# New engine orders in the last two tiles of a fused attention and feed-forward kernel

**Profile.** How to read it: one execution, slowest core, us unless ns; L and a number is a source line. 1 busy time by engine, 2 the same in 40 slices (tenths; PEclk the granted TensorE clock), 3 DMA queues, 4 the chain that set the end, 5 groups by cost and what they waited for, 6 DMA issues and landing times.

```text
span 457.8 us, 7945 instructions
## 1 busy us (share of the span) xinstructions
PE 438.4 (96%) x2298; PEld 367.0 (80%) x2298; DVE 360.7 (79%) x1075; ACT 329.2 (72%) x597; POOL 216.3 (47%) x194
## 2 busy tenths in 40 slices
PE   7698999999999999999999999999999999999893
PEld 6576878888888888888888888888888888887682
DVE  5777897978879797888878787887878787887525
ACT  3557488677877877787787778778777778767662
POOL 2565154354726435472643547264454635344442
PEclk9979999999999999999999999999999999999998
DMA  8200000201010020101001010100101010100101
GB/s 290 90 1 24 1 24 1 69 4 46 24 47 23 3 66 0 46 23 46 23 23 45 0 46 23 46 23 33 36 0 46 25 47 1 47 0 1 47 0 49
DMA packets 20262, 15.88 MB, mean 35 GB/s; under 512 B 1040, under 2 KB 17808, under 8 KB 19984
## 3 DMA queue, kind: packets, MB, share of 16 engines
q1 hardware_dynamic: 19664, 15.21, 10.1%
q10 hardware_dynamic: 576, 0.41, 0.4%
HBM read 7.48 MB, written 4.19 MB: 26 GB/s over the span
## 4 chain that ended last, share of the span: by engine, by line
PE 86%; DVE 5%; ACT 3%; issue 2%; POOL 2%; DMA 1%; POOLq 0%; DVEq 0%; ACTq 0%
PE ps_h L1050 46%; PE ps_z L1050 18%; PE ps_att L1007 3%; PE ps_att L1018 3%; PE ps_att L1028 3%; PE ps_z L981 2%; PE ps_att L1020 2%; PE ps_z L992 2%; PE ps_att L999 2%; PE ps_att L981 1%; PE ps_z L1038 1%; DVE gate L737 1%; DVE h_a L745 1%; POOL rstd L315 1%; DVE ha_lo L665 1%
## 5 line engine op out<-in xcount | busy, mean ns | idle before, releaser
L482 ACT ACTIVATE h_g<-ps_h,scales 128x512 f32<-128x512 f32 x127 | 87.2, 687 | 54.5 <-PE ps_h L1050 54.1
L321 POOL TENSOR_TENSOR hc_lo<-h_g,hc_hi 128x512 fp32r<-128x512 f32 x47 | 60.5, 1287 | 99.1 <-ACT hc_hi L484 71.2
L1050 PE MATMUL ps_h<-hb_hi,w_hi 128*128 128x512 f32 (+1 forms) x256 | 101.9, 398 | 1.7 <-ACT hc_hi L484 1.7
L1050 PE MATMUL ps_h<-ha_lo,w_hi 128*128 128x512 f32 x256 | 100.5, 393 | 1.4 <-DVE ha_lo L665 0.8
L1050 PE MATMUL ps_h<-ha_hi,w_hi 128*128 128x512 f32 x256 | 101.6, 397 | 0.0
L1050 PE MATMUL ps_h<-hb_lo,w_hi 128*128 128x512 f32 (+1 forms) x256 | 99.4, 389 | 0.0
L315 POOL TENSOR_TENSOR rstd<-var_eps,neg_half 128x4 f32<-128x4 f32 x63 | 63.7, 1011 | 43.3 <-DVE var_eps L662 40.0
L665 DVE TENSOR_TENSOR ha_lo<-h_a,ha_hi 128x512 fp32r<-128x512 f32 x61 | 54.1, 887 | 18.3 <-ACT ha_hi L470 18.3
L321 POOL TENSOR_TENSOR hb_lo<-h_g,hb_hi 128x512 fp32r<-128x512 f32 x48 | 61.7, 1286 | 11.7 <-ACT hb_hi L484 11.7
L470 ACT ACTIVATE ha_hi<-h_a 128x512 fp32r<-128x512 f32 x64 | 40.6, 635 | 27.8 <-DVE h_a L745 27.8
L464 ACT ACTIVATE tanh_z<-ps_z,half_s 128x512 f32<-128x512 f32 x63 | 43.4, 689 | 20.4 <-PE ps_z L1050 20.4
(11 more groups left out here) (169 smaller groups left out, 757.2 us busy)
## 6 DMA issues: line engine op xcount, KB each, us to landing
x_in<-in_x SPq DMA_DIRECT2D x15, 256.0 KB, 2.8
x_late<-x SPq DMA_DIRECT2D x15, 256.0 KB, 2.4
out<-result SPq DMA_DIRECT2D x15, 256.0 KB, 2.6
w_raw<-in_ffn_w SPq DMA_DIRECT2D x2, 1024.0 KB, 8.7
w_raw<-in_ffn_w SPq DMA_DIRECT2D x1, 512.0 KB, 5.8
x_in<-in_x SPq DMA_DIRECT2D x2, 128.0 KB, 3.0
w_raw<-in_ffn_w SPq DMA_DIRECT2D x1, 256.0 KB, 9.9
out<-result SPq DMA_DIRECT2D x2, 128.0 KB, 2.6
```

The costliest lines, as they stand in the source:

```text
L321: nc.gpsimd.tensor_tensor(lo[:, m, :], h_g[m][:], hi[:, m, :].bitcast(F32), ALU.subtract).then_inc(lo_done, 1)
L482: nc.scalar.activation(h_g[m][:], ps_h[m % 2][:], ACT.Gelu, scale=s_m).then_inc(done, 1)
L1050: return nc.tensor.matmul(out, w, half if exact else half.bitcast(F32), start=start, stop=stop)
```

**Starting point.**

- time, median of 3 runs: 459.73 us (459.55 to 459.77)
- the profiled execution, own time: 459.58 us
- its span in the trace: 457.8 us
- mean granted TensorE clock: 0.989 of full speed
- TensorE (PE) busy: 438.4 us, 96%
- VectorE (DVE) busy: 360.7 us, 79%
- ScalarE (ACT) busy: 329.2 us, 72%
- GpSimd (POOL) busy: 216.3 us, 47%
- share of TensorE in the chain that ended last: 86%

**Task.**

```python
def _tlin(x, w, s):
    return jnp.einsum('bsi,oi->bso', x, w) * s
h = jax.nn.silu(_tlin(x, w1_w, w1_s)) * _tlin(x, w2_w, w2_s)
h = jax.nn.gelu(_tlin(h, h1_w, h1_s), approximate=False)
h = jax.nn.gelu(_tlin(h, h2_w, h2_s), approximate=False)
return _tlin(h, w3_w, w3_s)
...
x = x + _layernorm(_L0_attn_ref(_layernorm(x, axis=-1), L0_attn_Wq, L0_attn_bq, L0_attn_Wk, L0_attn_bk, L0_attn_Wv), axis=-1)
x = x + _layernorm(_L0_ffn_ref(_layernorm(x, axis=-1), L0_ffn_w1_w, L0_ffn_w1_s, L0_ffn_w2_w, L0_ffn_w2_s, L0_ffn_h1_w, L0_ffn_h1_s, L0_ffn_h2_w, L0_ffn_h2_s, L0_ffn_w3_w, L0_ffn_w3_s), axis=-1)
```

**Modification.** In tile 14 ScalarE no longer normalises the output of tile 13 (`ffn_normed`), and its third tanh and second rounding stand ahead of the first Gelu of layer 2. VectorE computes the low part of x2T between the token statistics and the variances, does the second `ha_low` after the third gate, and `ffn_bias` later. GpSimd waits for x2 before its first low part and leaves the residual of tile 13 to the last tile. In tile 15 ScalarE normalises tile 13 after its first Gelu pair and GpSimd adds the residual. VectorE's normalisation of tile 14 stands ahead of its last low parts instead of behind them; GpSimd computes the inverse root for it one low part earlier and adds that residual after VectorE's last low part. TensorE gets one more wait, for the moved normalisation, ahead of the transposes of tile 14.

```diff
--- before.py
+++ after.py
@@ -368,23 +368,28 @@
             def without_attention(tile):
                 ahead1, behind = after(tile), before(tile)
                 inverse_root(ahead1, 2)
+
+                wait(pool, x2_done, count(ahead1))
                 gelu_low(tile, 0, 1)
                 gelu_low(tile, 1, 1)
                 gelu_low(tile, 2, 1)
                 inverse_root(behind, 3)
-                residual2(behind)
                 gelu_low(tile, 0, 2)
                 gelu_low(tile, 1, 2)
                 gelu_low(tile, 2, 2)
 
             def last_body(tile):
+                behind = before(tile)
                 gelu_low(tile, 0, 1)
+                residual2(before(behind))
                 gelu_low(tile, 1, 1)
                 gelu_low(tile, 2, 1)
                 gelu_low(tile, 0, 2)
+                inverse_root(behind, 3)
                 gelu_low(tile, 1, 2)
-                inverse_root(before(tile), 3)
-                residual2(before(tile))
+
+                pool.wait_ge(hc_lo_last, count(tile) + 1)
+                residual2(behind)
 
             t0, t1 = (0, 0), (0, 1)
             pool.wait_ge(table_in, 16)
@@ -543,11 +548,10 @@
                 gelu(tile, 3, 1)
                 tanh_half(ahead1, 0)
                 tanh_half(ahead1, 1)
-                ffn_normed(behind)
                 silu_rounded(ahead1, 0)
+                tanh_half(ahead1, 2)
+                silu_rounded(ahead1, 1)
                 gelu(tile, 0, 2)
-                silu_rounded(ahead1, 1)
-                tanh_half(ahead1, 2)
                 silu_rounded(ahead1, 2)
                 gelu(tile, 1, 2)
                 tanh_half(ahead1, 3)
@@ -556,9 +560,12 @@
                 gelu(tile, 3, 2)
 
             def last_body(tile):
-                for m in range(K):
+                behind = before(tile)
+                gelu(tile, 0, 1)
+                ffn_normed(before(behind))
+                for m in range(1, K):
                     gelu(tile, m, 1)
-                ffn_scaled(before(tile))
+                ffn_scaled(behind)
                 for m in range(K - 1):
                     gelu(tile, m, 2)
 
@@ -754,9 +761,12 @@
                 wait(dve, hi_done, count(tile, K, m + 1))
                 lo_part(lo[:, m, :], h_g[m][:], hi[:, m, :], lo_done)
 
-            def ffn_stats(tile):
+            def ffn_token_stats(tile):
                 wait(dve, ffn_ps, count(tile))
                 token_stats(tile, 3, lambda c: ps_ffn[:, chunk(c)])
+
+            def ffn_stats(tile):
+                ffn_token_stats(tile)
                 variances(tile, 3)
 
             def xs_scaled_mean(tile):
@@ -832,19 +842,20 @@
                 gelu_low(behind, K - 1, 2)
                 variances(ahead1, 2)
                 x2_normed(ahead1)
-                ffn_stats(behind)
+                ffn_token_stats(behind)
                 x2T_low(ahead1)
-                ffn_bias(behind)
+                variances(behind, 3)
                 gelu_low(tile, K - 1, 1)
                 silu_gate(ahead1, 0)
                 silu_times(ahead1, 0)
                 silu_gate(ahead1, 1)
                 silu_times(ahead1, 1)
                 ha_low(ahead1, 0)
-                ha_low(ahead1, 1)
                 silu_gate(ahead1, 2)
                 silu_times(ahead1, 2)
+                ha_low(ahead1, 1)
                 ha_low(ahead1, 2)
+                ffn_bias(behind)
                 silu_gate(ahead1, 3)
                 silu_times(ahead1, 3)
                 ha_low(ahead1, 3)
@@ -854,6 +865,12 @@
                 gelu_low(behind, K - 1, 2)
                 gelu_low(tile, K - 1, 1)
                 ffn_stats(behind)
+                dve.wait_ge(ln_rstd[3], count(behind))
+                dve.wait_ge(result_done, count(before(behind)))
+                for c in range(CHUNKS):
+                    last = nc.vector.tensor_scalar(ffn_n[:, c, :], ps_ffn[:, chunk(c)], mean_var[:, 3, c, 0:1],
+                                                   rstd[:, 3, c:c + 1], sub, mult)
+                last.then_inc(ffn_n_done, 1)
 
                 dve.wait_ge(hc_lo_done, count(tile, K - 1, K - 2))
                 dve.wait_ge(hc_hi_done, count(tile, K, K - 1))
@@ -861,12 +878,6 @@
                 for h in range(2):
                     dve.wait_ge(hc_hi_done, count(tile, K) + h)
                     lo_part(hc_lo[:, K - 1, half(h)], h_g[K - 1][:, half(h)], hc_hi[:, K - 1, half(h)], hc_lo_last)
-                dve.wait_ge(ln_rstd[3], count(behind))
-                dve.wait_ge(result_done, count(before(behind)))
-                for c in range(CHUNKS):
-                    last = nc.vector.tensor_scalar(ffn_n[:, c, :], ps_ffn[:, chunk(c)], mean_var[:, 3, c, 0:1],
-                                                   rstd[:, 3, c:c + 1], sub, mult)
-                last.then_inc(ffn_n_done, 1)
 
             nc.vector.memset(neg_half[:], -0.5).then_inc(consts_done, 1)
             nc.vector.memset(ones[:], 1.0).then_inc(consts_done, 1)
@@ -1105,6 +1116,9 @@
                 def ffn_transposed(tile):
                     wait(pe, ffnT_done, count(tile))
                     wait(pe, r_done, TILES if is_number(tile, TILES - 2) or is_number(tile, TILES - 1) else count(after(after(tile))))
+                    if is_number(tile, TILES - 2):
+
+                        wait(pe, ffn_n_done, count(before(tile)))
                     transpose4(ps_ffn, lambda c: ffnT[:, chunk(c)]).then_inc(ffn_ps, 1)
 
                 def first_body(tile):
```

**Outcome.** New time over old: 0.9973, so close to no change.

| | before | after |
|---|---|---|
| time, median of 12 runs each | 459.62 us | 458.27 us |
| span of the profiled execution | 457.8 us | 456.3 us |
| TensorE busy | 438.4 us | 438.0 us |

The ratio of the times is 0.9973 with a 95% interval of 0.9964 to 0.9982: faster by 1.2 us (0.8 to 1.7 us; the two medians differ by 1.35 us). That is on the forecast side and inside the forecast range, but about half of the forecast 2.3 us.

A forecast was written before the change was run, and what follows sets the result against it. TensorE was taken to set the time: 459.7 - 0.6 - 1.7 - 0.3 + 0.3 - 0.1 = 457.3 us, put at 457.4 us as a little wait may stay; range 456.6 to 458.7 us.

The forecast's parts named there:

- The step for the two waits: TensorE, last two tiles: waits of 0.6 us (x2T_lo) and 1.7 us (hc_hi) go, with perhaps 0.3 us of restarts.
- The step that failed: Last h_a of tile 14: taken to move up with the rest, with no term in the sum.
- the way to a slower kernel: Last h_a of tile 14 stays late: TensorE keeps its 2.3 us, pays 0.7 us, 460.6 us; slower 0.03.
- The cost of the moved normalisation: Last tile, ScalarE: 1.50 us behind the first Gelu pair makes the second 0.7 us late; TensorE loses 0.3 us.
- The tail: End of the kernel: ffn_n of 1.36 us leaves the stretch before the last statistics, gaining at most 0.1 us.
- GpSimd's wait for x2: GpSimd waiting for x2: said to have slack, with no term in the sum.

**Why the prediction was right, and where it was half the size.**

**What made the kernel faster: the new orders of ScalarE and VectorE in tile 14.** TensorE sets the time, and in the last two tiles it had two waits, 0.6 us for x2T_lo and 1.7 us for a hc_hi. Both are gone after the change. The stretch from the transposes of tile 13's output to the first block of the last tile fell from 16.56 to 13.78 us, by 2.78 us. With the order around x2T_lo alone put back, that stretch grew by 0.76 us and the kernel took 458.80 us. With the orders of tanh, rounding and low part alone put back, and the normalisation still away, it grew by 1.45 us, 1.2 us of it the same wait for hc_hi, and the kernel took 458.72 us. The kernel after the change takes 458.27 us, with the kernel before at 459.62 us beside it and at 459.29 us beside the two others. The intervals of the ratios overlap here, so both losses rest on the traces. The two are 2.21 of the 2.78 us; the remaining 0.57 us is put down to the leaving of the normalisation by subtraction, and no run shows it alone. Beside the new orders that leaving is worth 0.29 us: with the normalisation, its residual and `ffn_bias` back in tile 14 and only the orders new, the stretch was 14.07 us, and neither wait was there.

**The step for the two waits was right.** The prediction took off 0.6, 1.7 and 0.3 us for restarts, 2.6 us in all; 2.78 us went. A stretch between two starts is the right measure, for behind a matmul that waited the next one starts 0.33 us later instead of 0.23 us. The prediction's hc_hi was to come some 2 us earlier: it ended at 428.14 us before and at 425.25 us after, 0.34 us before TensorE came to it, and 0.76 us of the 2.89 us is the first wait. One reading in this step was off. The third gate was said to stand behind a second low part and a late tanh, but in the kernel before that tanh had ended at 424.09 us and the low part at 424.94 us: only the low part held the gate. How much the earlier tanh and the moved low part each gave was not measured.

**The step that failed: nothing new would hold the last h_a of tile 14.** The prediction's sum had no term for it; it named a late last h_a only as the way to a slower kernel, with the whole saving lost and 460.6 us. (The 2.3 us kept and 0.7 us more make 460.4 us; for the other 0.2 us it gave no working.) It was partly so. The changed kernel puts `ffn_bias`, an instruction of four elements per partition, just ahead of the last gate, at the time at which GpSimd computes a low part. It took 1.25 us, where the kernel before had it at 0.17 us, and ended with GpSimd's instruction. The gate started 0.98 us after its tanh was ready, and the last tile's first block took 2.74 us instead of 2.04 us: 0.70 us lost, and about 0.1 us more in the restart behind it. With `ffn_bias` alone moved behind the last low part, it took 0.15 us, the block took 1.95 us, and the kernel 457.05 us, with an interval of the ratio to the kernel before (0.9937 to 0.9963) that lies just below that of the change (0.9964 to 0.9982); by the traces the gain was 0.69 us. This is the main reason why 1.2 us and not 2.3 us were measured.

The Trainium skill, in "SBUF — State Buffer", section "Who interferes with whom", says that a VectorE instruction with two SBUF inputs contends with a GpSimd instruction that reads SBUF, and that the second one to start is blocked until the first has finished. The traces agree in each of the kernels: beside a GpSimd low part `ffn_bias` takes 1.25 us and ends within 0.03 us of it, in two kernels; with GpSimd idle it takes 0.15 to 0.17 us, in four.

**The cost of the moved normalisation came out at the forecast 0.3 us, in part by luck.** The second Gelu pair of the last tile was to be 0.7 us late, and was (0.71 us). The stretch from the last tile's second block to the last layer of tile 14 grew from 5.49 to 5.92 us. Of these 0.43 us, about 0.1 us is the restart behind the late last h_a; the stop for the second Gelu pair, with its own restart, cost 0.32 us. But the forecast knew nothing of a late h_a, which held TensorE back and so hid a part of it: with `ffn_bias` moved out of the way the same stop cost 0.54 us. The stretch fell back to 5.47 us when the normalisation, its residual and `ffn_bias` went back to tile 14. That kernel took 456.94 us, less than the changed one: ScalarE had room for the 1.50 us where it stood, next to 0.76 and 0.64 us of idle time. Moving these three was a loss of 0.85 us by the traces, 0.69 us of it through the place of `ffn_bias`.

**The tail gave nothing.** The prediction gave at most 0.1 us to VectorE's normalisation leaving the place ahead of the last statistics. From the last layer of tile 14 to the start of the last VectorE instruction it was 15.53 us before and 15.55 us after: the last statistics start 0.48 us after the start of the last transposes either way. GpSimd's wait for x2 made `x2_normed` faster (2.08 to 1.12 us), and TensorE's transposes of x2 started at 414.02 us before and 414.05 us after: no gain, no cost, as forecast.

**The sum by the traces:** -2.78 + 0.70 + 0.43 + 0.02 = -1.63 us in the last stretches, against 1.2 us (0.8 to 1.7 us) in the times. Ahead of them and in the last store the two traces differ by 0.03 and 0.10 us the other way, which makes the 1.5 us of the spans. The rest of the difference to the times is within their interval.

**What to carry to other kernels.**

When an order is changed to let one engine run ahead, walk the new order once more for instructions that meet each other for the first time, the smallest included: an instruction of four elements cost 1.25 us because it met GpSimd, and it stood ahead of the one gate that the next tile waited for. Put such bookkeeping behind the last critical instruction of its engine, not ahead of it. Before moving work off an engine, look at whether the engine waits at that place anyway; here it did for 1.40 of the 1.50 us, and even with `ffn_bias` out of the way the work was 0.16 us dearer where it went.

**What the runs showed of the hardware that was not expected.**

`ffn_n` on VectorE, which reads PSUM, took 1.36 us with GpSimd idle (before) and 1.37 us beside a GpSimd low part (after, from 443.69 us, with hc_lo from 443.63 us): such a reader isn't held up, where `ha_lo`, with two SBUF inputs, went from 0.68 to 1.37 us. GpSimd suffers as well when it comes second: in the last two tiles of the kernel after, its hc_lo took 1.51 and 1.53 us beside VectorE's two low parts, and 1.29 to 1.30 us otherwise.

A matmul of 512 columns that TensorE had to wait for reads 0.49 to 0.51 us instead of 0.39 us, and the next one, unless it had to wait too, starts 0.33 to 0.35 us after it instead of 0.23 us. The granted clock stood at 1.00 of the 2.4 GHz level meanwhile (428 to 431 us, in the kernel before and in the kernel after). The stops around the last h_a, which the view of waits puts at 0.2 us, cost 0.7 us from start to start against the kernel before.
